# Cross-attention's mask moved from a TensorE matmul to a VectorE add, with new instruction lists

## The chip, the cores and the metric

The kernel runs on one core of a Trainium2 chip. The metric is the device time of one execution in microseconds (us). The core's engines are TensorE (PE: matmuls, with PEld for its weight loads), VectorE (DVE), ScalarE (ACT), GpSimd (POOL) and SyncE (SP, which issues most DMAs). Each engine runs its own list of instructions in a fixed order, and they wait for each other through semaphores.

## What is computed

The program is one decoder layer in float32 on x of 8 batches x 112 rows x 512 columns: latent self-attention, a layer norm, cross-attention to a context, a second norm, a mixture of experts with shared experts, a third norm. The change lies in the cross-attention:

```python
qp = q @ Wq.T
kv = latent_kv @ Wkv_expand.T
k, v = jnp.split(kv, 2, axis=-1)
...
scores = jnp.einsum('bhqd,bhkd->bhqk', qh, kh) * inv_sqrt_d
causal = jnp.tril(jnp.ones((sq, sk), dtype=bool))
scores = jnp.where(causal, scores, jnp.finfo(scores.dtype).min)
attn = jax.nn.softmax(scores, axis=-1)
out = jnp.einsum('bhqk,bhkd->bhqd', attn, vh)
```

The mask is lower triangular in query and key, so of the 375 context rows only the first 112 can be seen, and the kernel loads no more.

## The kernel before

Every float32 product is made of three matmuls, on high and low parts of both operands (`three`, `product`), so most results leave their PSUM bank twice: ACT copies the high part, and DVE subtracts it for the low part (`low`).

Both attentions work in four groups (`NG`) of four heads (`GH`). Within a group of the cross-attention there are steps, each with a kind and a number:

- `K`, `Q`, `V`, `W`: the group's keys, queries and values by halves of the batches, and the output projection by tiles of 128 rows. They share banks 6 and 7 in turn. ACT takes the high part and DVE the low part of K, Q and V; of W, DVE adds the product to `acc`. The keys then go through DMAs (`spread_keys`, L584) into `kb`, block by block for the heads.
- `S` j: the scores of batch j, 112 queries x 448 (four heads of 112 keys), in bank j % 2. PE puts the mask in first (`mask`, L1603: the identity times a bf16 mask, `identb` and `maskb`), and accumulates three matmuls on it (L1776 to L1786). DVE takes the negated maximum of each head from the bank (`row_max`, L1148), ACT makes the four exponentials from the bank into `Pt` and their sums (`probabilities`, L886). PE's step waits for the exponentials of the batch two before, since they read the same bank.
- `N` j: DVE inverts the sums, POOL multiplies `Pt` by them. `T` j: PE turns `Pt` into bank 2 + j % 2, ACT and DVE take the parts PT_hi and PT_lo. `Z` j: PE weighs the values in bank 4 + j % 2, and ACT and DVE copy the heads out to `zf` for every second batch, which POOL splits.

The order on each engine is written out by hand-readable lists (`X_PE`, `X_ACT`, `X_DVE`, `X_POOL` for the loop, `X_PRE_...` before it, `X_LAST_...` after it, `ATT_...` the same for the self-attention). `turns` runs them: a lead-in, a loop over three groups, and a last list. In the loop's lists an item that begins with `NEXT` belongs to the next group. Of group g, steps S 5 to S 7 stand at the head of an iteration and S 0 to S 4 of the next group behind them; X_LAST holds S 5 to S 7 of the last group, the output projection's rest, the second norm (STAT2, VAR2, ROOT2, ROW2), the turning of the normed rows (U2, whose low part DVE writes into `x2T_lo`) and the first units of the feed-forward (FF).

The self-attention masks otherwise: its scores come out with keys on the partitions (`G`), DVE adds a mask to them on the way to the SBUF tile `sT` (L1259), and PE turns them back into a bank (its `S`), where maximum and exponentials read them as above. After its last S, `sT` lies unused.

Of the kernel before, what the change touches and what calls it, by code (L numbers as in the profile page):

```python
# [20 lines left out]
P = 128  # L21
# [90 lines left out]
def ln_part(i, r):  # L112
# [26 lines left out]
    ("SB", 1), ("S", 0), ("G", 1), ("Q", 2, 1), ("G", 2), ("S", 1), ("B", 0), ("SB", 2), ("B", 1), ("T", 0), ("S", 2),  # L139
    ("Q", 3, 1), ("B", 2), ("Z", 0), ("T", 1), ("G", 3), ("G", 4), ("Z", 1), (NEXT, "SA", 0), ("S", 3), ("S", 4),  # L140
    ("T", 2), ("G", 5), (NEXT, "O", 0), ("B", 3), ("Z", 2), (NEXT, "SA", 1), ("S", 5), (NEXT, "E", 0), ("T", 3),
    ("G", 6), ("W", 0), (NEXT, "A", 0), ("G", 7), (NEXT, "SA", 2), ("T", 4), (NEXT, "R", 0), ("Z", 3), ("W", 1),
    (NEXT, "E", 1), (NEXT, "A", 1), ("S", 6), ("T", 5), ("Z", 4), ("S", 7), ("W", 2), (NEXT, "A", 2), ("Z", 5),
# [20 lines left out]
ATT_POOL = [
    ("N", 0), ("N", 1), ("N", 2), ("N", 3), ("N", 4), (NEXT, "O", 0), (NEXT, "R", 0), ("N", 5), ("N", 6), ("N", 7),
# [15 lines left out]
ATT_LAST_DVE = [  # L181
# [7 lines left out]
ATT_LAST_POOL = [  # L189
    ("N", 0), ("N", 1), ("N", 2), ("N", 3), ("N", 4), ("LK",), ("KZ",), ("N", 5), ("N", 6), ("CX",), ("N", 7), ("L",)]  # L190
# [1826 lines left out]
```

## Time and profile before

| | us |
|---|---|
| median of 3 runs | 839.01 (838.66 to 839.76) |
| the profiled execution | 837.5 |
| its span, first to last instruction | 835.7 |
| PE busy | 816.4 |
| DVE busy | 530.9 |
| ACT busy | 456.7 |
| POOL busy | 241.1 |

The profile comes from one execution of its own, whose time stands in the second row; times in it are counted from the span's start. Busy time is the time in which an engine has an instruction under way. Matmuls overlap: one of 448 columns lasts about 0.37 us and the next begins 0.2 us after it, so durations can't be summed to a path. The chain of work that ended last goes back from the program's end, at each step to what released it, and counts each moment once. The cross-attention runs from about 323 to 446 us.

### The profile page before, as it was taken

Reading aid. Unit: us, or ns where it says so; the run is one execution under the profiler, and the core shown is the slowest. Engines: PE = TensorE matmul, PEld = TensorE weight load, DVE = VectorE, ACT = ScalarE, POOL = GpSimd, SP = SyncE. Lnnn points to the kernel's source line nnn. Section 1 sums busy time; section 2 is a strip of 40 time slices with the busy share of each in tenths; the row PEclk is TensorE's granted clock in tenths of the full one; section 3 lists DMA queues with packets and bytes.
Section 4 is the critical chain, followed back from the end, with each engine's and each line's share of the span. In section 5 each row is a group of like instructions: output and inputs, shape, how many; then the busy total and the mean of one; then the engine's idle time right before and its main releaser. Section 6 shows DMA issues by size and latency. Waiting matters only on the chain.

```text
span 835.7 us, 13323 instructions
## 1 busy us (share of the span) xinstructions
PE 816.4 (98%) x4270; PEld 698.3 (84%) x4270; DVE 530.9 (64%) x994; ACT 456.7 (55%) x1189; POOL 241.1 (29%) x284
## 2 busy tenths in 40 slices
PE   7999999999999999999999999999999999999997
PEld 5887888888888888888867788888889888888885
DVE  4657746854854777778797566355655656656466
ACT  6427445643743666887786524254746737557050
POOL 0142311231132141655562005312332332320520
PEclk9999999999999999999999999999999999999999
DMA  9113413241260343312220306444555645634522
GB/s 347 66 45 114 179 56 85 92 168 41 72 230 17 83 163 93 88 41 58 56 74 1 101 3 226 150 125 140 190 181 173 227 140 176 211 131 139 141 73 89
DMA packets 42749, 99.99 MB, mean 120 GB/s; under 512 B 16016, under 2 KB 24080, under 8 KB 41584
## 3 DMA queue, kind: packets, MB, share of 16 engines
q1 hardware_dynamic: 31648, 61.62, 23.1%
q0 software_dynamic: 11056, 37.79, 13.9%
q8 instruction: 27, 0.44, 0.2%
q14 instruction: 18, 0.15, 0.1%
HBM read 71.59 MB, written 20.97 MB: 111 GB/s over the span
## 4 chain that ended last, share of the span: by engine, by line
PE 89%; DVE 4%; ACT 3%; issue 1%; DMA 1%; SPq 1%; DVEq 0%; ACTq 0%
PE ps L1553 71%; PE ps L1716 4%; PE ps L1900 2%; PE ps L1574 2%; PE ps L1613 2%; PE ps L1890 2%; PE ps L1724 1%; PE ps L1784 1%; ACT Pt L890 1%; DMA kb<-kx 1%; PE ps L1902 1%; SPq L589 1%; DVE stats L1173 1%; PE ps L1568 1%; PE ps L1605 0%
## 5 line engine op out<-in xcount | busy, mean ns | idle before, releaser
L645 POOL TENSOR_TENSOR Pt<-Pt,rowinv 112x448 f32<-112x448 f32 x64 | 59.6, 936 | 169.2 <-DVE rowinv L1157 169.0
L890 ACT ACTIVATE Pt<-ps,negmax 112x112 f32<-112x112 f32 x256 | 87.2, 358 | 26.9 <-DVE negmax L1150 26.4
L1553 PE MATMUL ps<-x2T_hi,ws_hi 128*128 128x448 f32 x256 | 95.3, 372 | 1.6 <-DVE x2T_lo L1094 1.6
L1553 PE MATMUL ps<-x2T_hi,ws_lo 128*128 128x448 f32 x256 | 93.6, 366 | 0.0
L1553 PE MATMUL ps<-x2T_lo,ws_hi 128*128 128x448 f32 x256 | 93.6, 365 | 0.0
L1553 PE MATMUL ps<-w_hi,h_hi 128*128 128x512 f32 x224 | 89.9, 401 | 0.0
L1021 ACT ACTIVATE hf<-ps,b 128x448 f32<-128x448 f32 x64 | 40.6, 634 | 88.0 <-PE ps L1553 87.3
L1553 PE MATMUL ps<-w_hi,h_lo 128*128 128x512 f32 x224 | 88.5, 395 | 0.0
L1553 PE MATMUL ps<-w_lo,h_hi 128*128 128x512 f32 x224 | 88.4, 395 | 0.0
L1094 DVE TENSOR_TENSOR h_lo<-hf,h_hi 128x448 fp32r<-128x448 f32 x64 | 39.9, 623 | 45.8 <-ACT h_hi L1022 45.6
L1439 DVE TENSOR_TENSOR acc<-ps,acc 128x512 f32<-128x512 f32 x56 | 38.6, 689 | 45.0 <-PE ps L1553 45.0
L769 POOL DMA_INDIRECT wg<-in_wtab,ix_i x29 | 31.0, 1069 | 112.0 <-DVE ix_i L1424 61.2
L1553 PE MATMUL ps<-qkT_hi,wa_hi 128*128 128x448 f32 x144 | 54.2, 377 | 1.3 <-DVE wa_lo L1097 0.6
L819 ACT ACTIVATE PT_hi<-ps 112x448 fp32r<-112x448 f32 x64 | 34.8, 545 | 37.2 <-PE ps L1613 37.1
L1167 DVE TENSOR_TENSOR acc<-ps,acc 128x512 f32<-128x512 f32 x56 | 38.6, 689 | 25.8 <-PE ps L1553 25.7
L890 ACT ACTIVATION_READ_ACCUMULATOR Pt<-ps,negmax 112x1 f32 x256 | 53.7, 210 | 0.0
L1553 PEld LDWEIGHTS ps<-x2T_hi,ws_hi 128*128 128x128 f32 x256 | 48.1, 188 | 6.4 <-POOL ws_lo L653 2.0
L1553 PE MATMUL ps<-qkT_hi,wa_lo 128*128 128x448 f32 x144 | 52.6, 366 | 0.0
L1553 PE MATMUL ps<-qkT_lo,wa_hi 128*128 128x448 f32 x144 | 52.6, 365 | 0.0
L1553 PEld LDWEIGHTS ps<-x2T_lo,ws_hi 128*128 128x128 f32 x256 | 48.2, 188 | 4.3
L1553 PEld LDWEIGHTS ps<-x2T_hi,ws_lo 128*128 128x128 f32 x256 | 48.1, 188 | 4.1
L1553 PEld LDWEIGHTS ps<-w_hi,h_lo 128*128 128x128 f32 x224 | 42.1, 188 | 10.1
(289 smaller groups left out, 2212.3 us busy)
## 6 DMA issues: line engine op xcount, KB each, us to landing
stage<-in_wf SPq DMA_DIRECT2D x30, 513.0 KB, 4.2
rows_in<-in_zeros SPq DMA_DIRECT2D x30, 256.0 KB, 5.5
xs<-rows_in POOLq DMA_DIRECT2D x29, 256.0 KB, 4.3
rows_out<-yb POOLq DMA_DIRECT2D x29, 256.0 KB, 2.7
stage<-in_wb SPq DMA_DIRECT2D x4, 1280.0 KB, 5.7
stage<-in_wa SPq DMA_DIRECT2D x8, 512.0 KB, 4.4
qr<-ro_hi SPq DMA_DIRECT2D x64, 56.0 KB, 1.9
qr<-ro_lo SPq DMA_DIRECT2D x64, 56.0 KB, 1.9
```

Source lines behind the costliest of these rows:

```text
L645: nc.gpsimd.tensor_tensor(p, p, rowinv[0:S, b % 2, :].unsqueeze(2).broadcast_to([S, GH, S]), ALU.mult).then_inc(norm_done, 1)
L769: return pool.indirect_dma_start(dst, None, table, bass.IndirectOffsetOnAxis(ap=index, axis=0))
L819: return nc.scalar.activation(dst, src, ACT.Copy, **kw)
L890: last = nc.scalar.activation(Pt[0:S, b % 2, h * S:(h + 1) * S], ps[0:S, b % 2, h * S:(h + 1) * S], ACT.Exp, bias=negmax[0:S, b % 2, h:h + 1],
L1021: nc.scalar.activation(hf[:, q % 4, :], ps[:, q % 3, 0:HALF], ACT.Gelu, bias=bias)
L1094: return nc.vector.tensor_tensor(dst, src, f32(hi), ALU.subtract)
L1167: nc.vector.tensor_tensor(acc[:, t, :], ps[:, 6 + at.bank, :], acc[:, t, :], ALU.add)\
L1439: V.tensor_tensor(acc2[:, t, :], ps[:, 3 + m % 2, :], (acc2 if n else acc)[:, t, :], ALU.add)\
L1553: ins = mm(dst, w, x, start=start and i == 0, stop=stop and i == len(ops) - 1, skip_group_check=not (start and stop))
L1574: ins = mm(ps[0:S, b, :], w, x, start=k == 0 and i == 0, stop=k == KD - 1 and i == 2, skip_group_check=True)
L1613: ins = nc.tensor.transpose(ps[0:S, 2 + b % 2, h * S:(h + 1) * S], Pt[0:S, b % 2, h * S:(h + 1) * S], ident[0:S, 0:S])
L1716: ins = mm(heads(bank[0:S, 0:GH * S]), w, x, start=i == 0, stop=i == len(ops) - 1)
```

## The change

The mask matmul and its bf16 constants go. PE's three score matmuls now begin the accumulation themselves. A new function adds a float32 mask (`maskq`, loaded from DRAM) on DVE as the scores leave their bank for the half j % 2 of `sT`; a new semaphore, `x_masked`, tells PE that the bank is free and DVE's maximum that the tile is written. Maximum and exponentials read `sT`. The add waits for the scores and for the exponentials of the batch two before, which read the same half of `sT`.

```diff
+            def masked_scores(g, m, b):
+
+                dve.wait_ge(sc_done, m + 1)
+                dve.wait_ge(exp_done, m + 1)
+                nc.vector.tensor_tensor(sT[0:S, b % 2, :].rearrange("p (h k) -> p h k", h=GH),
+                                        ps[0:S, b % 2, 0:GH * S].rearrange("p (h k) -> p h k", h=GH),
+                                        maskq[0:S, :].unsqueeze(1).broadcast_to([S, GH, S]), ALU.add)\
+                    .then_inc(x_masked, 1)
+                dve.wait_ge(x_masked, 2 + B * g + b + 1)
+                row_max(m, b, sT)
+
-            def row_max(m, b):
+            def row_max(m, b, scores):
                 dve.wait_ge(sc_done, m + 1)
                 nc.vector.tensor_reduce(negmax[0:S, b % 2, :],
-                                        ps[0:S, b % 2, 0:GH * S].rearrange("p (h k) -> p h k", h=GH),
+                                        scores[0:S, b % 2, 0:GH * S].rearrange("p (h k) -> p h k", h=GH),
...
-                                                ps[0:S, b % 2, h * S:(h + 1) * S], ACT.Exp,
+                                                scores[0:S, b % 2, h * S:(h + 1) * S], ACT.Exp,
...
-                    pe.wait_ge(exp_done, m + j + 1)
+                    if isinstance(g, int) and g == 0 and j < 2:
+                        pe.wait_ge(exp_done, m + j + 1)
+                    pe.wait_ge(x_masked, B * g + j + 1)
...
-                    mask(ps[0:S, j % 2, 0:GH * S], maskb, identb)
...
-                        ins = mm(ps[0:S, j % 2, 0:GH * S], w, x, start=False, stop=i == 2,
-                                 skip_group_check=True)
+                        ins = mm(ps[0:S, j % 2, 0:GH * S], w, x, start=i == 0, stop=i == 2)
...
-            for dst, name in ((ident, "ident"), (maskf, "mask"), (wnorm, "wnorm")):
+            for dst, name in ((ident, "ident"), (maskf, "mask"), (maskq, "maskq"), (wnorm, "wnorm")):
...
-            act.wait_ge(c_ld, 64)
-            copy(identb[0:S, :], ident[0:S, 0:S])
-            copy(maskb[0:S, :], maskf[0:S, :]).then_inc(const_done, 1)
...
-                pe.wait_ge(const_done, 1)
...
+    o["maskq"] = np.where(np.arange(P)[:, None] < np.arange(S), f(-3.0e38), f(0))
```

All the lists of both attentions, for PE, ACT, DVE and POOL, are written anew, save those of the self-attention's lead-in. Two of their lines, of the loop of the cross-attention:

```diff
 X_ACT = [
-    ("S", 4), ("Z", 1), ("T", 3), (NEXT, "L"), ("S", 5), (NEXT, "K", 0), ("X",), ("T", 4), ("S", 6), ("Z", 3),
+    ("S", 4), ("Z", 1), (NEXT, "L"), ("T", 3), ("X",), (NEXT, "K", 0), ("S", 5), ("T", 4), (NEXT, "Q", 0), ("S", 6),
...
 X_PE = [
-    ("Z", 1), ("S", 5), ("T", 3), ("S", 6), ("Z", 2), (NEXT, "K", 0), ("Z", 3), ("T", 4), (NEXT, "Q", 0), ("T", 5),
+    ("Z", 1), ("S", 5), ("T", 3), ("S", 6), (NEXT, "K", 0), ("Z", 2), ("T", 4), ("S", 7), (NEXT, "Q", 0), ("Z", 3),
```

What stands in a row on the engines, in the program as built (a name in brackets is a semaphore that the instruction waits for). PE at the head of an iteration of the cross-attention's loop, its first score step (S 5), before (Z 1 ends with the first two rows):

```order
L1553 MATMUL ps<-PT_lo,vN_hi 128x448
L1553 MATMUL ps<-PT_hi,vN_lo 128x448
L1777 REGISTER_ALU
L1778 ISA [waits exp_done]
L1779 REGISTER_ALU [waits kb_ld1]
L1605 MATMUL ps<-identb,maskb 112x448 [waits x_Q_free]
L1784 MATMUL ps<-kb,qx_hi 112x448 x2
L1784 MATMUL ps<-kb,qx_lo 112x448
```

The same place now, where `x_masked` is told by DVE's add:

```order
L1562 MATMUL ps<-PT_lo,vN_hi 128x448
L1562 MATMUL ps<-PT_hi,vN_lo 128x448
L1782 REGISTER_ALU
L1783 ISA [waits x_masked]
L1784 REGISTER_ALU [waits kb_ld1]
L1788 MATMUL ps<-kb,qx_hi 112x448 [waits x_Q_free]
```

The mask matmul is gone, and the step waits for an add of DVE where it waited for exponentials of ACT.

DVE in the same loop, from the maximum of S 5 to that of S 6, before:

```order
L1150 TENSOR_REDUCE negmax<-ps 112x4 [waits sc_done]
L1160 REGISTER_ALU
L1094 TENSOR_TENSOR PT_lo<-ps,PT_hi 112x448 [waits pt_hi]
L1293 ISA
L1094 TENSOR_TENSOR kx<-ps,kx 128x448 [waits x_K_hi]
L1156 REGISTER_ALU
L1157 RECIPROCAL rowinv<-rowsum 112x4 [waits exp_done]
L1150 TENSOR_REDUCE negmax<-ps 112x4 [waits sc_done]
```

And now:

```order
L1150 TENSOR_TENSOR sT<-ps,maskq 112x448 [waits exp_done,sc_done]
L1154 REGISTER_ALU
L1159 TENSOR_REDUCE negmax<-sT 112x4 [waits sc_done,x_masked]
L1169 REGISTER_ALU
L1092 TENSOR_TENSOR PT_lo<-ps,PT_hi 112x448 [waits pt_hi]
L1302 ISA
L1092 TENSOR_TENSOR kx<-ps,kx 128x448 [waits x_K_hi]
L1165 REGISTER_ALU
L1166 RECIPROCAL rowinv<-rowsum 112x4 [waits exp_done]
L1150 TENSOR_TENSOR sT<-ps,maskq 112x448 [waits exp_done,sc_done]
L1154 REGISTER_ALU
L1159 TENSOR_REDUCE negmax<-sT 112x4 [waits sc_done,x_masked]
```

The order of the other work is the same here; an add stands ahead of each maximum, and the maximum waits for it.

DVE in the tail, behind the first two rows of the second norm, up to the low part of x2T for which the feed-forward waits, before:

```order
L1316 COPY zf<-ps 32x112 [waits zs_lo,z_done]
L1316 COPY zf<-ps 32x112
L1173 BN_STATS stats<-acc 128x6 [waits x_W_free]
L1094 TENSOR_TENSOR x2T_lo<-ps,x2T_hi 128x4x128 [waits lt_hi] x2
L1167 TENSOR_TENSOR acc<-ps,acc 128x512 [waits acc_ld,job_done]
L1094 TENSOR_TENSOR x2T_lo<-ps,x2T_hi 128x4x128 [waits lt_hi] x2
```

And now:

```order
L1176 TENSOR_TENSOR acc<-ps,acc 128x512 [waits acc_ld,job_done]
L1203 TENSOR_SCALAR acc<-acc,mv,rstd 128x512 [waits ln_inv]
L1092 TENSOR_TENSOR x2T_lo<-ps,x2T_hi 128x4x128 [waits lt_hi] x4
L1176 TENSOR_TENSOR acc<-ps,acc 128x512 [waits acc_ld,job_done] x2
L1182 BN_STATS stats<-acc 128x6 [waits x_W_free] x3
```

One statistics step and one output add moved behind the four low parts.

## Rows read from the trace of the kernel before

**Rows 1.** The page's first part: busy us (share) and instructions of each engine.

```profile
PE 816.4 (98%) x4270; PEld 698.3 (84%) x4270; DVE 530.9 (64%) x994; ACT 456.7 (55%) x1189; POOL 241.1 (29%) x284
```

**Rows 2.** The chain that ended last: shares of the span by engine.

```profile
PE 89%; DVE 4%; ACT 3%; issue 1%; DMA 1%; SPq 1%; DVEq 0%; ACTq 0%
```

**Rows 3.** Stretches: length, then busy PE, PEld, DVE, ACT, POOL, clock, DMA, GB/s.

```profile
316.00:338.60 22.60, 22.60 (x139) 19.38 (x137) 17.65 (x39) 16.85 (x55) 7.37 (x8) 1.00 0.37 97
...
367.40:395.80 28.40, 28.20 (x165) 24.45 (x164) 21.71 (x46) 21.69 (x89) 16.01 (x21) 1.00 0.24 55
...
424.20:446.60 22.40, 18.65 (x90) 12.98 (x88) 20.84 (x50) 16.35 (x55) 15.26 (x26) 0.92 0.22 69
```

**Rows 4.** Groups of PE: count | busy us, mean ns | idle us before, releaser.

```profile
L1605 PE MATMUL ps<-identb,maskb 112*112 112x448 bf16 x32 | 11.5, 360 | 0.7 <-DMA kb<-kx 0.7
```

**Rows 5.** The chain in order of time, third iteration: start us, us, what.

```profile
415.15 0.19 PE ps L1605
415.34 0.62 PE ps L1784 x3
415.96 0.38 PE ps L1613 x4
```

**Rows 6.** Groups of DVE, whole program, columns as in rows 4.

```profile
L1094 DVE TENSOR_TENSOR h_lo<-hf,h_hi 128x448 fp32r<-128x448 f32 x64 | 39.9, 623 | 45.8 <-ACT h_hi L1022 45.6
...
L1150 DVE TENSOR_REDUCE negmax<-ps 112x4 f32<-112x448 f32 x64 | 39.2, 613 | 2.6 <-PE ps L1784 1.7 <-PE ps L1724 0.5
...
L1094 DVE TENSOR_TENSOR qa_lo<-ps,qa_hi 128x448 fp32r<-128x448 f32 x32 | 20.0, 624 | 35.0 <-ACT qa_hi L819 34.6
...
L1259 DVE TENSOR_TENSOR sT<-ps,maskf 112x448 f32<-112x448 f32 x32 | 19.6, 614 | 2.8 <-PE ps L1716 2.3
...
L1157 DVE RECIPROCAL rowinv<-rowsum 112x4 f32<-112x4 f32 x64 | 11.1, 174 | 18.2 <-ACT Pt L890 17.2
L1316 DVE COPY zf<-ps 32x224 f32<-32x224 f32 x28 | 11.0, 393 | 0.9 <-PE ps L1553 0.3
```

**Rows 7.** Timeline of DVE, two places: start us, us, instruction.

```profile
372.68 0.59 DVE L1150 TENSOR_REDUCE negmax<-ps 112x4 f32<-112x448 f32 x1
373.19 0.61 DVE L1094 TENSOR_TENSOR PT_lo<-ps,PT_hi 112x448 fp32r<-112x448 f32 x1
...
439.40 0.17 DVE L1186 RECIPROCAL rstd<-rstd 128x4 f32<-128x4 f32 x1
439.60 0.16 DVE L1188 SCALAR_TENSOR_TENSOR minus<-mv,rstd 128x4 f32<-128x4 f32 x1
```

**Rows 8.** Waits from 338.6 to 424.2: us in total, times, longest.

```profile
DVE rowinv L1157 <- ACT Pt L890: 9.1, 10, 1.5
...
DVE kx L1094 <- ACT kx L819: 5.1, 6, 1.5
```

**Rows 9.** Groups of ACT, whole program, columns as in rows 4.

```profile
L819 ACT ACTIVATE wx_hi<-stage 128x512 fp32r<-128x512 f32 x8 | 5.1, 637 | 0.0
L819 ACT ACTIVATE vN_hi<-ps 112x512 fp32r<-112x512 f32 x8 | 4.8, 597 | 0.2 <-PE ps L1553 0.2
...
L819 ACT ACTIVATE qx_hi<-ps 128x448 fp32r<-128x448 f32 x8 | 4.4, 545 | 0.7 <-PE ps L1553 0.6
```

**Rows 10.** Timeline of PE at the feed-forward's start; in brackets the idle time before.

```profile
446.57 0.45 PE L1553 MATMUL ps<-x2T_hi,ws_hi 128*128 128x448 f32 x1 [1.61 <-DVE x2T_lo L1094]
```

**Rows 11.** Timeline of DVE in the tail.

```profile
442.62 0.69 DVE L1173 BATCH_NORM_STATS2 stats<-acc 128x6 f32<-128x512 f32 x1
...
444.55 0.68 DVE L1167 TENSOR_TENSOR acc<-ps,acc 128x512 f32<-128x512 f32 x1
```

**Rows 12.** Waits of PE from 60 to 316, the largest: columns as in rows 8.

```profile
PE ps L1716 <- DVE qa_lo L1094: 1.1, 1, 1.1
```

**Rows 13.** Timeline of ACT and of DVE at the start.

```profile
14.72 0.30 ACT L819 ACTIVATE identb<-ident 112x112 bf16<-112x112 f32 x1 [0.30 <-DMA tab<-in_tab]
...
19.13 0.20 DVE L1115 RECIPROCAL rinv<-ss_root 112x8 f32<-112x8 f32 x1 [2.47 <-ACT ss_root L848]
```

More of the change, by code:

```diff
@@ L138 @@
 ATT_PE = [
[L139 to L143, printed above, removed]
@@ new lines @@
+    ("T", 2), (NEXT, "O", 0), (NEXT, "E", 0), (NEXT, "SA", 0), ("T", 3), ("S", 5), ("G", 6), ("Z", 2),
+    (NEXT, "SA", 1), ("W", 0), ("T", 4), ("G", 7), ("Z", 3), (NEXT, "A", 0), ("S", 6), ("SB", 2), ("Z", 4),
+    (NEXT, "R", 0), (NEXT, "A", 1), ("W", 1), ("W", 2), ("T", 5), (NEXT, "SB", 0), (NEXT, "E", 1), ("S", 7), ("Z", 5),
+    (NEXT, "A", 2), (NEXT, "O", 1), (NEXT, "Q", 0, 0), ("T", 6), (NEXT, "Q", 1, 0), ("W", 3), (NEXT, "Q", 2, 0),
+    ("T", 7), ("Z", 6), (NEXT, "Q", 3, 0), ("W", 4), (NEXT, "R", 1), (NEXT, "G", 0), ("Z", 7), (NEXT, "Q", 0, 1),
@@ new lines @@
+    (NEXT, "E", 0), ("T", 3), ("Z", 1), ("S", 4), (NEXT, "O", 0), ("T", 4), ("Z", 2), ("S", 5), ("Z", 3),
+    (NEXT, "A", 0), (NEXT, "O", 1), (NEXT, "R", 0), (NEXT, "A", 1), ("Z", 4), ("S", 6), ("T", 5), (NEXT, "A", 2),
+    ("S", 7), (NEXT, "Q", 0, 0), (NEXT, "Q", 1, 0), ("Z", 5), (NEXT, "SB", 0), ("T", 6), (NEXT, "Q", 2, 0),
+    (NEXT, "R", 1), ("Z", 6), (NEXT, "E", 1), ("T", 7), (NEXT, "Q", 3, 0), (NEXT, "Q", 0, 1), ("Z", 7),
+    (NEXT, "Q", 1, 1)]
+ATT_DVE = [
+    ("S", 0), ("G", 1), ("SB", 1), ("N", 0), ("Q", 2, 1), ("G", 2), ("SB", 2), ("B", 0), ("S", 1), ("B", 1), ("S", 2),
+    ("T", 0), ("N", 1), ("Q", 3, 1), ("B", 2), ("T", 1), ("G", 3), ("N", 2), ("G", 4), ("S", 3), (NEXT, "SA", 0),
+    ("B", 3), ("G", 5), ("N", 3), ("S", 4), ("T", 2), (NEXT, "R", 0), ("Z", 0), (NEXT, "O", 0), (NEXT, "E", 0),
+    ("Z", 1), ("T", 3), ("S", 5), ("N", 4), (NEXT, "SA", 1), ("G", 6), (NEXT, "SA", 2), ("W", 0), ("G", 7), ("Z", 2),
+    ("T", 4), (NEXT, "A", 0), ("Z", 3), ("N", 5), (NEXT, "A", 1), ("W", 1), ("S", 6), ("W", 2), ("T", 5), ("N", 6),
+    (NEXT, "E", 1), (NEXT, "A", 2), ("S", 7), (NEXT, "O", 1), (NEXT, "Q", 0, 0), ("N", 7), ("Z", 4),
+    (NEXT, "Q", 1, 0), (NEXT, "SB", 0), ("W", 3), ("Z", 5), ("T", 6), (NEXT, "Q", 2, 0), (NEXT, "Q", 3, 0), ("T", 7),
+    ("Z", 6), ("W", 4), (NEXT, "G", 0), (NEXT, "Q", 0, 1), ("W", 5), ("Z", 7), (NEXT, "R", 1), (NEXT, "Q", 1, 1),
+    ("W", 6)]
@@ L211 @@
-    ("W", 5), ("W", 6)]
+    ("Z", 1), ("S", 5), ("T", 3), ("S", 6), (NEXT, "K", 0), ("Z", 2), ("T", 4), ("S", 7), (NEXT, "Q", 0), ("Z", 3),
+    ("T", 5), (NEXT, "K", 1), (NEXT, "V", 0), (NEXT, "S", 0), ("Z", 4), ("T", 6), (NEXT, "S", 1), ("W", 0), ("Z", 5),
+    (NEXT, "S", 2), ("T", 7), (NEXT, "S", 3), (NEXT, "Q", 1), ("W", 1), ("Z", 6), (NEXT, "T", 0), ("Z", 7), ("W", 2),
+    (NEXT, "T", 1), ("W", 3), (NEXT, "S", 4), ("W", 4), (NEXT, "V", 1), ("W", 5), (NEXT, "Z", 0), (NEXT, "T", 2),
+    ("W", 6)]
@@ L223 @@
+    (NEXT, "S", 3), ("Z", 7), ("W", 2), ("W", 3), (NEXT, "T", 0), (NEXT, "N", 2), ("W", 4), (NEXT, "S", 4),
+    (NEXT, "V", 1), (NEXT, "N", 3), (NEXT, "T", 1), ("W", 5), ("W", 6)]
 X_POOL = [
-    (NEXT, "LK"), ("N", 4), (NEXT, "L"), ("Z", 1), ("N", 5), ("Z", 3), ("X",), ("N", 6), ("N", 7), ("Z", 5),
-    (NEXT, "N", 0), (NEXT, "N", 1), (NEXT, "N", 2), ("Z", 7), (NEXT, "N", 3)]
+    (NEXT, "LK"), ("N", 4), (NEXT, "L"), ("N", 5), ("X",), ("Z", 1), ("N", 6), ("N", 7), ("Z", 3), (NEXT, "N", 0),
+    (NEXT, "N", 1), ("Z", 5), ("Z", 7), (NEXT, "N", 2), (NEXT, "N", 3)]
@@ L334, in build @@
         eps = sb("eps", [P, 2])
-        warm = sb("warm", [P, 1])
+        warm = sb("warm", [P, 2])
         minus = sb("minus", [P, TT])
@@ L343, in build @@
         both = ctx.enter_context(ExitStack())
-        identb = sb("identb", [P, S], BF16, at=both)
-        maskb = sb("maskb", [P, S], BF16, at=both)
+        maskq = sb("maskq", [P, S], at=both)
         maskf = sb("maskf", [P, S], at=both)
@@ L825, in _ @@
             act.wait_ge(one_set, 3)
-            nc.scalar.activation(warm[:, :], one[:, :], ACT.Sqrt)
+            nc.scalar.activation(warm[:, 0:1], one[:, :], ACT.Sqrt)
             for k in range(KD):
@@ L874, in function_ready @@
             def function_ready(func):
-                nc.scalar.activation(warm[:, :], one[:, :], func)
+                at = 0 if func == ACT.Sqrt else 1
+                nc.scalar.activation(warm[:, at:at + 1], one[:, :], func)
             def split_l(g):
@@ L884, in turned, with probabilities @@
                      ps[:, TURN_BANK[i][t], :].rearrange("p (c s) -> p c s", c=KD)).then_inc(lt_hi, 1)
-            def probabilities(m, b):
+            def probabilities(m, b, scores):
                 act.wait_ge(max_done, m + 1)
@@ L1097, in low_scaled @@
                 return nc.vector.scalar_tensor_tensor(dst, src, scale, f32(hi), ALU.mult, ALU.subtract)
-            for s_, n in ((pt_free, 2), (z_free, 2), (fw_lo, 4), (h_lo_done, 4),
+            for s_, n in ((pt_free, 2), (z_free, 2), (x_masked, 2), (fw_lo, 4), (h_lo_done, 4),
                           (y_free, 2), (a_free["W"], 1), (x_free["W"], 1)):
@@ L1601, in heads @@
                 return ap.rearrange("p (h s) -> p h s", h=GH)
-            def mask(dst, w, x):
-                mm(heads(dst), w[0:S, :], x[0:S, :].unsqueeze(1).broadcast_to([S, GH, S]), start=True,
-                   stop=False, skip_group_check=True)
             def transposes(m, b):
```

74 lines of the change are left out of this document (28 added, 46 removed), and 50 rows, old and new, of tables (ATT_LAST_ACT, ATT_LAST_DVE, ATT_LAST_PE, X_LAST_ACT).

## The prediction

> **What bounds the kernel now.** I read the engine totals first: TensorE (PE) is busy 816.4 of 835.7 us, VectorE (DVE) 64% of it [rows 1]. The chain of work that ended last agrees: 89% of it is PE [rows 2]. So an instruction taken off PE can shorten the program, and one added to DVE is free only where DVE has room. The change touches the cross-attention stage, so the table of stretches comes next [rows 3]. The stage has a lead-in (316.0 to 338.6 us, five of the 32 batch steps), three iterations of a loop (28.8, 28.4 and 28.4 us, eight steps each; the middle one is shown) and a tail (424.2 to 446.6, three steps). In the loop PE is busy 28.20 of 28.40 us and DVE 21.71, so PE sets its length and DVE has 6.7 us free. In the tail PE is busy 18.65 of 22.40 and DVE 20.84: there DVE leads and PE waits. These two stretches are the argument.
>
> **What the mask costs PE.** By duration a mask matmul is 360 ns [rows 4], but matmuls overlap, so I take the chain, which counts only the time that each adds: 0.19 us for the mask, 0.62 for the three score matmuls behind it [rows 5]. Removed: 32 x 0.19 = 6.1 us of PE, 8 x 0.19 = 1.5 in an iteration. That is a gain only where PE stays the bound.
>
> **What the mask costs DVE.** The new add has a twin in the old trace: self-attention's mask add, also 112x448, from a bank plus a mask into the same tile, at 614 ns. The maximum behind it now reads SBUF and waits for the add. DVE's reads cost the same here: a subtraction of 448 columns takes 623 ns with both sources in SBUF and 624 with one in a bank, so I leave the maximum at 613 [rows 6]. The wait between dependent instructions is priced by a reciprocal at 439.40 that lasts 0.17 and whose reader starts at 439.60: 0.03 us. Independent neighbours overlap instead: the maximum at 372.68 lasts 0.59 and the next instruction starts 0.51 later, 0.08 early [rows 7]. So a step costs DVE 0.614 + 0.03 = 0.64 us more, up to 0.72 if it also loses one overlap. Eight steps: 5.2 us (5.8 at most).
>
> **The loop.** PE's new floor is 28.4 - 1.5 = 26.9 us. DVE's new busy time is 21.7 + 5.2 = 26.9. Two engines with equal work, each in a fixed order, cannot hide each other's waits, so the question is how much of DVE's 6.7 us of waiting survives. In the three iterations it waited 9.1 us for exponentials and 5.1 for the high part of the keys (kx) [rows 8]. The new lists go after both. ScalarE (ACT) now copies the keys ahead of batch 5's four exponentials, PE makes the keys one product earlier, and a score step no longer waits for the exponentials of the batch two before, only for its add, so scores can run further ahead.
>
> What is left I add up along the lists. PE, from Z 1 on, with 0.62 for a product of three, 0.38 for four transposes [rows 5] and 12 x 0.205 = 2.45 for a Q: it comes to Z 2 after Z 1, S 5, T 3, S 6, K 0 at 2.9 us, and is through Q 0 after Z 2, T 4, S 7 and Q 0 at 7.0; with ACT's copy of 0.545 [rows 9] the Q is ready for DVE at 7.5. DVE, with 0.80 for a Z (two copies), 0.20 for a reciprocal [rows 6], 0.54 for a low part (0.62 less the overlap) and 1.17 for a masked step, has 5.7 us of list ahead of that Q, so it runs 1.8 behind PE. Its low part for Z 2 is then ready at 1.5 + 1.8 = 3.3: PE waits 0.4. In the same way I find 0.4 at T 4 (a normalisation) and 0.5 at the next S 0, where the spread of the keys was waited for before, 0.7 in all [rows 4]; these are partly one wait. I estimate 0.8 us per iteration: **27.7 us**, a gain of 0.7, 2.1 over three. Bounds: 26.9 (no wait, -4.5) and 29.6 (DVE keeps the 1.7 us an iteration for the keys and a third of the 3.0 for exponentials, +3.6). I stay nearer to the lower end because the two largest waits are those that the lists shorten.
>
> The exponentials now read SBUF. ACT's copies of 512 columns take 637 ns from SBUF and 597 from a bank [rows 9]: 40 ns more, over 32 exponentials 1.3 us an iteration. ACT is busy 21.69 of 28.40 [rows 3], so 23.0 of 27.7 covers it; without cover it costs those 1.3. The Trainium skill (VectorE: DVE Perf Modes, section on the TRN2 errata) speaks against this half of the change and for the other: it gives ScalarE a fixed 224 cycles from SBUF against 172 from PSUM, and VectorE 58 against 120. An estimate from that page is 43 ns more per exponential, with which the two copies agree, and 65 ns less per maximum, which the two subtractions do not show. By the page's figure for the maximum an iteration would have 0.5 us more room on DVE, and if half of that counts, the whole would come out 0.8 lower.
>
> **The lead-in.** Five masks leave PE: 0.95 us. DVE is busy 17.65 of 22.60 there [rows 3] and takes 3.2 more, which fits, but the first steps are a chain (score, add, maximum, exponentials, normalisation, transposes) that is 0.64 longer with little work beside it. I take -0.6 (-0.95 to +0.6).
>
> **The tail.** PE's saving is worth nothing here: it waits 1.61 us for DVE's last low part of x2T before the feed-forward starts at 446.57 [rows 10]. DVE gets three adds, 3 x 0.64 = 1.9 us. The new list puts one statistics step (0.69) and one output add (0.68) [rows 11] behind that low part, which takes 1.4 away. I take +0.6 (-1.4 if the adds fall into DVE's 1.6 us of idle, +1.9 if the moved pair saves nothing).
>
> **Self-attention and the start.** The lists of the self-attention are new too, with no work added. PE's waits there come to 2.4 us from 60 to 316, in five entries; the largest, 1.1 for a low part of Q [rows 12], stays, because the steps ahead of it stand as they stood. A masked score, for which PE waits after it, now stands ahead of a weight split on DVE. I take -0.3 (-1.3, all but that one, to +1.0 by as much the other way). At the start two ACT copies go, and one more load of a mask joins the queue ahead of the tables; DVE first uses these at 19.13, behind a square root of ACT [rows 13], 4 us after ACT's old copy at 14.72, which waited for the last of the tables to land. So zero either way; without that cover one issue, 0.5 us. The wait for the old constants stood at the first score of self-attention, 40 us after they were made: zero.
>
> **The sum.** -0.6 - 2.1 + 0.6 - 0.3 = -2.4 us. The profiled execution took 837.5 (span 835.7), so it would take 835.1; the median of the runs is 839.0, 1.5 above it, and I take the same difference from that: **836.6 us**.
>
> **The rivals.**
> 1. Full gain: DVE's waits vanish in its fuller list, the loop runs at 26.9, the lead-in gains all, the tail comes out even: -4.5 - 0.95 - 0.3 = -5.8, 833.2 us. For it: DVE's waits are for ACT and PE, which both come earlier. Against it: no room is left on either engine, and no stretch of the old trace has DVE full.
> 2. Swallowed: the loop comes to 28.2, the tail to +1, self-attention to nothing: -0.6 - 0.6 + 1.0 = about 0, 839 us. For it: the equal sums; what leaves PE comes back as waits for DVE.
> 3. Slower: DVE becomes the bound of the loop. Its list holds a step's add and maximum behind a wait for the scores, and all that is queued behind them (low parts, output adds that free banks, copies of z) waits too. It decides once more than 1.5 us of DVE's 6.7 survive in an iteration, since 26.9 + 1.5 is the old 28.4. With 2.7 kept it is 29.6: +3.6, tail +1.9, the rest -0.6: +4.9, 843.9 us. With 2.0 kept it is some 841.
> 4. The masks were hidden, so nothing is saved: the chain shows them in line between products [rows 5], so this has no chance of its own beside 2.
>
> **How the numbers follow.** A chance of 0.42 for the forecast (834.5 to 837.3), 0.13 for full gain, 0.25 for swallowed, 0.20 for slower. A measurement of this kernel can tell about 0.2%, 1.7 us, from no change. So faster 0.55, same 0.25, slower 0.20. The range leaves out the part of the full gain below 833.2 and the half of the slower case above 841.0.
>
> **What would show it.** Right: iterations of 27 to 28 us with PE and DVE both busy above 95%; maxima on sT near 613 ns and adds near 614; no idle on DVE ahead of kx; the feed-forward's first matmul about 2 us before 446.6. Wrong in the loop: an iteration at or above 28.4 with PE idle ahead of transposes, Z products or scores, released by DVE. Wrong on costs: a step well above 0.64, or exponentials that make ACT the last to release. Wrong on self-attention: a cross-attention that starts more than 1 us from where it starts now.

## The result, and the profile after

The changed kernel takes **836.91 us** (median of 10 runs, 836.61 to 837.36); the kernel before took 838.74 in the same sessions (10 runs, 837.18 to 839.76). The ratio is 0.9981, with a 95% interval of 0.9972 to 0.9989. That is 0.3 us from the forecast, but, as the rest shows, by misses of opposite sign. The profiled execution took 836.77 us (span 835.2), against 837.5 (835.7) before: it shows 0.7 us of the 1.8. Three executions of over 1100 us, one each of the kernel before, of e4 and of e12, are left out of the ratios and ranges below; the medians hardly move with them.

The first part of the page and its chain by engine, changed kernel ([rows 1, 2] before):

```profile
PE 812.3 (97%) x4238; PEld 694.8 (83%) x4238; DVE 551.6 (66%) x1026; ACT 458.1 (55%) x1187; POOL 244.2 (29%) x284
PE 84%; DVE 6%; issue 4%; ACT 3%; POOL 3%; DMA 0%; DVEq 0%; POOLq 0%
```

DVE is busy 20.7 us more, PE 4.1 less, and PE's share of the chain falls from 89% to 84%.

The stretches of the cross-attention, cut at marks that every trace has: the first product on the normed x, the first product of Z 1 (where an iteration begins; the prediction cut some 0.5 us later), and the feed-forward's first. Columns as in [rows 3], changed kernel:

```profile
323.44:338.26 14.82, 13.76 (x87) 11.99 (x86) 12.60 (x27) 12.91 (x46) 7.56 (x8) 1.00 0.47 129
338.26:367.16 28.90, 27.99 (x158) 22.92 (x156) 26.38 (x55) 23.10 (x90) 16.86 (x21) 1.00 0.25 56
367.16:395.14 27.98, 27.49 (x156) 23.02 (x156) 25.93 (x54) 22.51 (x89) 16.01 (x21) 1.00 0.24 56
395.14:423.71 28.57, 28.11 (x160) 23.72 (x159) 26.47 (x55) 23.03 (x93) 16.06 (x21) 1.00 0.20 41
423.71:446.18 22.47, 17.59 (x86) 13.13 (x84) 21.26 (x51) 17.11 (x56) 12.31 (x20) 0.92 0.22 68
```

All kernels of this study by the same marks (us):

| kernel | lead-in | the three iterations | tail | median |
|---|---|---|---|---|
| before | 14.4 | 29.0, 28.4, 28.4 | 22.8 | 838.7 |
| **changed** | 14.8 | 28.9, 28.0, 28.6 | 22.5 | 836.9 |
| e4: before, no mask | 14.0 | 29.0, 28.0, 28.2 | 23.5 | 838.3 |
| e2: old mask, new lists | 16.2 | 34.8, 34.1, 34.9 | 22.5 | 857.0 |
| e3: new mask, old lists | 16.2 | 32.8, 32.1, 32.1 | 25.5 | 854.0 |
| e5: thin add | 14.6 | 27.4, 26.8, 27.4 | 21.5 | 831.8 |
| e6: thin add, load put back | 14.9 | 29.2, 28.3, 28.9 | 22.7 | 837.1 |
| e7: old self-attention lists | 14.9 | 28.8, 28.0, 28.6 | 22.0 | 837.5 |
| e8: add and maximum in one | 14.8 | 27.9, 27.2, 27.8 | 22.2 | 834.4 |
| e9: one for all heads | 14.7 | 27.7, 27.1, 27.6 | 21.8 | 833.1 |

So 4.6 us of matmuls (24 masks of 0.19) left the loop, and the loop is 0.3 us shorter. What took their place stands in the chain of the second iteration (start us, us, what), changed kernel:

```profile
379.84 0.10 ACT Pt L888
379.97 0.06 DVE rowinv L1166
...
380.14 0.64 DVE sT L1150
...
381.34 0.62 DVE sT L1150
...
382.52 0.61 DVE PT_lo L1092
...
384.00 0.69 DVE acc L1176
...
386.98 0.68 DVE acc L1176
387.66 0.54 DVE sT L1150
...
389.71 0.70 DVE acc L1176
390.41 0.23 issue
390.64 0.47 PE ps L1562
```

From 379.97 to 390.41 the chain runs through DVE alone; "issue" is time in which the engine waited for nothing that the profile shows. PE works through this time too, but at its end its output product W 4 waits for a bank, which the add of W 2 has to empty:

```profile
390.64 0.47 PE L1562 MATMUL ps<-wx_hi,zx_hi 128*128 128x512 f32 x1 [0.47 <-DVE acc L1176]
```

DVE's waits over the three iterations (total, times, longest; [rows 8] before) are nearly gone, as the new lists meant it:

```profile
DVE rowinv L1166 <- ACT Pt L888: 3.3, 7, 0.8
...
DVE qx_lo L1095 <- ACT qx_hi L819: 0.7, 3, 0.3
...
DVE kx L1092 <- ACT kx L819: 0.2, 1, 0.2
```

9.1 us for exponentials became 3.3, and 5.1 for keys 0.2. DVE has its add's work in place of them.

### The profile page after: what moved, and what is told of

The parts are those of the page before. It is cut to its first block, busy times and chain, and to the rows that moved or that the text cites. A ratio compares the mean times of both kernels' runs of the same rounds, so it can differ in the third digit from the quotient of the medians.

```text
span 835.2 us, 13390 instructions
## 1 busy us (share of the span) xinstructions
PE 812.3 (97%) x4238; PEld 694.8 (83%) x4238; DVE 551.6 (66%) x1026; ACT 458.1 (55%) x1187; POOL 244.2 (29%) x284
## 4 chain that ended last, share of the span: by engine, by line
PE 84%; DVE 6%; issue 4%; ACT 3%; POOL 3%; DMA 0%; DVEq 0%; POOLq 0%
PE ps L1562 68%; PE ps L1719 3%; PE ps L1903 2%; PE ps L1583 2%; PE ps L1617 2%; PE ps L1893 2%; ACT Pt L888 1%; PE ps L1727 1%; POOL Pt L645 1%; DVE sT L1150 1%; DVE acc L1176 1%; PE ps L1905 1%; PE ps L1788 1%; DVE PT_lo L1092 1%; DVE zf L1325 1%
## 5 line engine op out<-in xcount | busy, mean ns | idle before, releaser
L645 POOL TENSOR_TENSOR Pt<-Pt,rowinv 112x448 f32<-112x448 f32 x64 | 62.5, 980 | 193.9 <-DVE rowinv L1166 193.4
L888 ACT ACTIVATE Pt<-ps,negmax 112x112 f32<-112x112 f32 x128 | 43.5, 358 | 15.4 <-DVE negmax L1159 15.4
L888 ACT ACTIVATE Pt<-sT,negmax 112x112 f32<-112x112 f32 x128 | 47.9, 378 | 4.3 <-DVE negmax L1159 4.1
```

The costliest lines, as they stand in the source:

```text
L645: nc.gpsimd.tensor_tensor(p, p, rowinv[0:S, b % 2, :].unsqueeze(2).broadcast_to([S, GH, S]), ALU.mult).then_inc(norm_done, 1)
L888: last = nc.scalar.activation(Pt[0:S, b % 2, h * S:(h + 1) * S], scores[0:S, b % 2, h * S:(h + 1) * S], ACT.Exp, bias=negmax[0:S, b % 2, h ...
```

## The experiments

**Mechanism and lists, one without the other.** e2 puts the new lists into the kernel before, whose PE still makes the mask and whose step waits for the exponentials; e3 puts the mechanism of DVE into the old lists. Two of the many list lines, as e2 changes them and e3 changes them back:

```diff
 X_PE = [
-    ("Z", 1), ("S", 5), ("T", 3), ("S", 6), ("Z", 2), (NEXT, "K", 0), ("Z", 3), ("T", 4), (NEXT, "Q", 0), ("T", 5),
+    ("Z", 1), ("S", 5), ("T", 3), ("S", 6), (NEXT, "K", 0), ("Z", 2), ("T", 4), ("S", 7), (NEXT, "Q", 0), ("Z", 3),
```

> The mask stays a matmul of PE and the maximum and exponentials read the bank, as before; only the lists of both attentions are the new ones. Theory A (the new lists pay only for room on DVE, and PE, which keeps its 28.2 us of work an iteration, sets the loop again): loop iterations of 28.4 us, tail 0.4 shorter than before, in all 838.3, ratio 0.999 to 1.000. Rival B (the lists themselves bring the 1.8 us, the mask nothing): 837, ratio 0.998.

> The mask is added by DVE as in the changed kernel, in the lists of before. Theory A (DVE has the add's 5.2 us more an iteration and keeps the old lists' waits for exponentials and keys, 2 to 3 us of them): iterations of 29 to 30 us, tail 1 to 2 longer, in all 841 to 844, ratio 1.003 to 1.006. Rival B (order matters little, the two mechanisms cost the same): 837 to 839, ratio 0.998 to 1.000.

Measured: e2 856.95 us, ratio 1.021 (1.0196 to 1.0225); e3 853.97, 1.0182 (1.0168 to 1.0197). Both theories missed e2 by 18 us or more, and e3 is 10 worse than the worse of its two. The waits of the loop in e2 (all of PE's) and in e3 (three rows of DVE and ACT):

```profile
PE ps L1607 <- ACT Pt L892: 12.0, 9, 2.0
```

```profile
ACT Pt L887 <- DVE negmax L1158: 21.8, 17, 2.1
...
DVE rowinv L1165 <- ACT Pt L887: 11.4, 13, 1.6
...
DVE kx L1091 <- ACT kx L818: 5.4, 6, 1.6
```

In e2 PE waits for the exponentials that must leave the bank before its mask may enter; an iteration then takes 34 to 35 us. The granted clock is 0.95 in each of them, 1.00 in the other kernels' iterations, so a part of the 6 us more may be the clock. The new lists let scores run ahead, and it is the add on DVE, which empties the bank early, that allows it here. In e3 DVE keeps every wait of [rows 8] (9.1 and 5.1 before, 11.4 and 5.4 now) and has the add on top, so ACT waits 21.8 us for maxima. Each half of the change costs 15 to 18 us without the other, so a price for one of them alone says little of both.

**What the mask was worth on PE.** e4 takes the mask matmul out of the kernel before:

```diff
-                    mask(ps[0:S, j % 2, 0:GH * S], maskb, identb)
...
-                        ins = mm(ps[0:S, j % 2, 0:GH * S], w, x, start=False, stop=i == 2,
-                                 skip_group_check=True)
+                        ins = mm(ps[0:S, j % 2, 0:GH * S], w, x, start=i == 0, stop=i == 2)
```

> The kernel before without the mask matmul: the mask is left out, nothing takes its place, and the first score matmul begins the accumulation. It prices what leaves PE. Theory A (0.19 us a step, all of it on the path in lead-in and loop): loop iterations of 26.9 to 27.1 us, lead-in 0.9 shorter, tail the same, in all 833 to 834, ratio 0.994. Rival B (what leaves PE comes back as waits of PE for transposes and products even with no load added to DVE): iterations of 27.8 or more, 836 to 837, ratio 0.998.

Measured: 838.34 us, ratio 0.999 (0.9981 to 0.9999). Rival B, and by more than it said: with all masks gone, and nothing in their place, the loop gains 0.5 us and the program 0.8. Its second iteration shows why (chain: start us, us, what):

```profile
371.11 0.86 ACT Pt L890 x5
...
372.19 0.56 ACT kx L819
...
372.78 0.64 DVE kx L1094
...
373.44 0.60 SPq L589
...
374.08 0.61 SPq L589
...
375.39 2.42 DMA kb<-kx
...
377.85 0.86 PE ps L1783 x3
```

The keys of the next group go from their bank through ACT, DVE, the issues of SP and a DMA of 2.4 us before PE may make its next scores. The trace of the kernel before has the same chain in the same iteration:

```profile
371.46 0.57 ACT kx L819
372.05 0.64 DVE kx L1094
372.70 0.60 SPq L589
...
374.65 2.49 DMA kb<-kx
377.14 0.04 issue
377.19 0.40 PE ps L1605
```

There it already set PE's step at 377.19, and from 367.8 to 377.2, a third of the iteration, the chain did not touch PE. Three of the eight steps, S 5, S 6 and S 7 (their masks start at 367.58, 368.76 and 376.02), lie beside it, so that their masks could not count; and behind the rest of PE's work stand, in e4's chain, exponentials, output copies and POOL's normalisations, which had been only some tenths shorter.

**DVE's load, or the longer way of a step.** e5 shortens the add to 8 columns and leaves every wait; e6 puts the time back as a second maximum that nobody reads:

```diff
-                nc.vector.tensor_tensor(sT[0:S, b % 2, :].rearrange("p (h k) -> p h k", h=GH),
...
+                nc.vector.tensor_tensor(sT[0:S, b % 2, 0:8], ps[0:S, b % 2, 0:8], maskq[0:S, 0:8], ALU.add)\
...
                 row_max(m, b, sT)
+                nc.vector.tensor_reduce(load[0:S, :], sT[0:S, b % 2, :].rearrange("p (h k) -> p h k", h=GH), AX, ALU.max)
```

> The changed kernel with an add of 8 columns in place of 448: all waits and lists stay, DVE has 0.5 us less per step (4.2 in an iteration of 25.9 busy). The mask and the scores are left out of what maximum and exponentials read. Theory A (DVE's load sets the second half of each iteration, from the normalisation of S 7 to the output adds): PE becomes the bound, iterations of 27.0 to 27.5 us, 832.5 to 834, ratio to before 0.993 to 0.995. Rival B (a chain of latencies through ACT, POOL and the keys' DMAs stands right behind PE, as in the kernel before without its mask, where the loop gained only 0.2 an iteration): iterations of 28.0 or more, 836, ratio 0.997.

> As the run with the thin add, and a second maximum of the same tile (0.61 us) behind the first, written to a tile that nobody reads: DVE's load is back, but not on a step's own way from scores to exponentials. Left out as there. Theory A (the load counts, wherever it stands in DVE's list): as the changed kernel, 28.3 to 28.6 us an iteration, 836.5 to 837.5. Rival C (the longer way from scores to exponentials counts, not the load): as with the thin add, 27.0 to 27.5 an iteration, 833.

Measured: e5 831.82 us, ratio 0.9913 (0.9899 to 0.9926); e6 837.08, 0.998 (0.9971 to 0.999). Theory A in both, e5 0.7 beyond its faster end. The second iteration of e5, and of e6 (columns as in [rows 3]):

```profile
365.51:392.31 26.80, 26.80 (x156) 22.93 (x156) 22.70 (x54) 22.52 (x89) 16.04 (x21) 1.00 0.26 59
```

```profile
367.00:395.32 28.32, 27.68 (x156) 22.96 (x156) 26.49 (x62) 22.52 (x89) 16.07 (x21) 1.00 0.24 56
```

Without the load PE is busy for the whole 26.80 us: that is PE's floor, which the prediction put at 26.9. With it back, though off the step's own way, the iteration is 0.3 us longer than in the changed kernel (28.3 against 28.0) and the whole as slow (837.1 against 836.9). So the work on DVE eats the gain, and not the later exponentials. It also shows the worth of the lists together with a bank that is emptied early: with the thin add they reach the floor, which e4, with the old lists and the old wait for exponentials, did not (28.0).

As e5 has the same list of PE as the changed kernel, the starts of its matmuls show where the time goes. From the last product ahead of S 2 to S 3, first the changed kernel, then e5:

```profile
380.43 0.37 PE L1562 MATMUL ps<-PT_hi,vN_lo 112*128 112x448 f32 x1
...
382.01 0.66 PE L1788 MATMUL ps<-kb,qx_hi 128*112 128x448 f32 x2
```

```profile
378.82 0.36 PE L1560 MATMUL ps<-PT_hi,vN_lo 112*128 112x448 f32 x1
...
379.97 0.64 PE L1786 MATMUL ps<-kb,qx_hi 128*112 128x448 f32 x2
```

That is 1.58 us against 1.15: S 2 and S 3 start 0.06 us after the end of DVE's adds for S 0 and S 1 (380.14 and 381.34 in the chain above). From the last product of S 4 to W 4 it is 0.84 (389.80 to 390.64) against 0.20. These two places make 1.07 of the 1.18 us between the two iterations; the first falls into gaps of PE so short that its busy time covers them.

**The self-attention's lists.** e7 is the changed kernel with the `ATT_...` lists of before; the first rows that differ:

```diff
 ATT_PE = [
-    ("S", 0), ("G", 1), ("SB", 1), ("Q", 2, 1), ("G", 2), ("S", 1), ("B", 0), ("B", 1), ("T", 0), ("S", 2),
+    ("SB", 1), ("S", 0), ("G", 1), ("Q", 2, 1), ("G", 2), ("S", 1), ("B", 0), ("SB", 2), ("B", 1), ("T", 0), ("S", 2),
```

> The changed kernel with the self-attention's lists of before. The traces give the new ones 0.2 us (predicted 0.3). Theory A (the lists there are worth that, and no more): 837.1, ratio 0.998. Rival B (the 1.1 us by which the medians differ more than the profiled executions lie in the self-attention): 838, and executions that spread over 2.5 us as those of before, not over 0.8.

Measured: 837.46 us, ratio 0.998 (0.9971 to 0.9989), runs from 836.66 to 838.1. That is between the two theories, nearer to A by the time, and with a spread of 1.4 us between theirs. The intervals don't tell it from the changed kernel; the traces do: from the self-attention's first score product to the lead-in's first product the changed kernel takes 259.9 us, e7 and the kernel before 260.2.

**Less work on DVE.** e8 lets one instruction per head add the mask and take the maximum; e9 one for all four heads, with one shift per row. First e8's edit, then what e9 has in place of its loop:

```diff
+                for h in range(GH):
+                    cols = slice(h * S, (h + 1) * S)
+                    ins = nc.vector.tensor_tensor_reduce(out=sT[0:S, b % 2, cols], in0=ps[0:S, b % 2, cols],
+                                                         in1=maskq[0:S, :], scale=-1.0, scalar=3.0e38,
+                                                         op0=ALU.add, op1=ALU.min,
+                                                         accum_out=negmax[0:S, b % 2, h:h + 1])
+                ins.then_inc(max_done, 1)
...
-                    pe.wait_ge(x_masked, B * g + j + 1)
+                    pe.wait_ge(max_done, m + j - 1)
```

```diff
+                nc.vector.tensor_tensor_reduce(out=heads(sT[0:S, b % 2, :]), in0=heads(ps[0:S, b % 2, 0:GH * S]),
+                                               in1=maskq[0:S, :].unsqueeze(1).broadcast_to([S, GH, S]),
+                                               scale=-1.0, scalar=3.0e38, op0=ALU.add, op1=ALU.min,
+                                               accum_out=negmax[0:S, b % 2, 0:1]).then_inc(max_done, 1)
```

> Add and maximum in one instruction per head: four of 112 columns, each writes the negated masked scores and their smallest value, which is the negated maximum; the exponentials read them with scale -1, and PE's next step in the bank waits for the maximum. A pair of full instructions takes 1.17 us of DVE a step now. Theory A (DVE's load sets the second half of an iteration): if the four take 0.8 us together, 3 us an iteration leave DVE, 27.2 an iteration and 833.5, ratio 0.993 to 0.995; if they take 1.4 or more, iterations of 29 and 839 or more. Rival B (latencies, not load): 836 to 837 either way.

> As the run with add and maximum in one, but one instruction of 448 columns a step: its smallest value serves all four heads as the shift of the softmax (the same result as long as the heads' maxima lie within some 80 of each other). Theory A (DVE's load sets the time): in the run before a step cost DVE 0.80 us (four starts 0.195 apart), now 0.61 to 0.70, against 0.64 with the thin add: iterations of 27.2 to 27.4 us, 831.8 to 833, ratio 0.992 to 0.993. Rival B (with 27.6 an iteration PE's 26.9 and the waits for keys and exponentials bound the loop already): 834, as with four.

Measured: e8 834.35 us, ratio 0.994 (0.9926 to 0.9954); e9 833.08, 0.9934 (0.992 to 0.9947). Theory A in both, by size a little less than it asked (833.5 and at most 833). e8 is some 2.6 us faster than the changed kernel and computes the same, the best version found that asks nothing more of the data; e9 asks that the heads' maxima lie near each other. The new instructions in e8, and in e9 (groups, columns as in [rows 6]):

```profile
L1153 DVE CUSTOM_DVE_ANT_0 sT<-ps,maskq 112x112 f32<-112x112 f32 x128 | 27.2, 270 | 2.2 <-PE ps L1790 1.6
...
L1153 DVE DVE_READ_ACCUMULATOR2_ANT negmax<- 112x1 f32 x128 | 10.6, 83 | 0.0
```

```profile
L1152 DVE CUSTOM_DVE_ANT_1 sT<-ps,maskq 112x448 f32<-112x448 f32 x32 | 19.6, 620 | 2.3 <-PE ps L1788 1.8
```

DVE's busy time in the second iteration and its length: 25.9 and 28.0 in the changed kernel, 23.5 and 27.2 in e8, 21.8 and 27.1 in e9, 22.7 and 26.8 in e5. The load is worth less and less as PE's floor comes near, and it is not all that counts: e9 has less of it than e5 and an iteration 0.25 longer. PE loses that at S 2, which starts 0.50 us after the product ahead of it (379.28 to 379.78, in e5 0.21), 0.06 after the end of DVE's instruction for S 0 (379.10, 620 ns), which must have left the bank.

**Why the medians differ more than the traces.** e1, e10 and e11 are the kernel before again.

> The kernel before, unchanged, for a second trace of it. The medians of ten runs differ by 1.8 us between the two kernels, the two profiled executions by only 0.7 (837.5 and 836.8). Theory A (the profiled execution of before was one of its shorter ones, and its executions differ among themselves by about 2 us in one stretch): ratio to itself 1.000, a time of 837.5 to 839.5, and one stretch of the trace other by 0.5 to 2 us. Rival B (the executions differ evenly, by the clock or by noise spread over the program): no stretch other by more than 0.3 us.

> One more trace of the kernel before. Both traced executions of it had a span of 835.7 us, its other ones 835.3 to 838.4 with a middle near 837. Theory A (its executions differ in one stretch): a span near 837 and one stretch longer by about 1 us. Rival B (the traced execution is always one of the short ones): 835.7 again, and the place stays unseen.

> The same once more, with the same two theories: a span near 837 with one stretch longer, or 835.7 again.

Measured: e1 839.21 us, ratio 1.0003 (0.9993 to 1.0012). Spans of the four traces of before: 835.7, 835.7, 836.2, 837.1. All agree from the first score product to the tail within 0.2 us. e1 leaves its question open, as its trace is as short as the first. The 836.2 (e10) began its scores 0.5 later, and the 837.1 (e11) has a tail of 24.1 us in place of 22.8, as theory A asked. Traces of other runs show that the start varies by more, with the same instructions: the first score product comes at 63.4 to 63.9 us in the four of before and at 64.6 and 64.3 in e4 and e12, which start as it does; at 63.6 in the changed kernel and at 65.2 in e7, which starts as that does. The tail by pieces (columns as in [rows 3]; the granted clock stands behind POOL's busy time), first kernel before as in the table, then e11:

```profile
438.00:442.00 4.00, 3.73 (x11) 2.42 (x12) 3.85 (x13) 2.35 (x6) 0.51 (x3) 0.57 0.00 0
442.00:446.00 4.00, 2.97 (x18) 2.14 (x18) 3.90 (x8) 2.54 (x6) 3.08 (x5) 1.00 0.00 0
```

```profile
438.00:442.00 4.00, 2.43 (x10) 1.39 (x10) 3.86 (x14) 2.25 (x5) 0.57 (x2) 1.00 0.01 2
442.00:446.00 4.00, 3.87 (x16) 3.64 (x17) 2.75 (x6) 2.85 (x7) 3.10 (x6) 0.57 0.00 0
```

In the first the clock is at its lower level, 1.2 GHz, for most of 438 to 442 us, where PE waits for DVE anyway (e10, whose clock does not fall, has the same tail of 22.8); in e11 for most of 442 to 446, where PE makes the output products whose adds stand in DVE's list ahead of the last low parts of x2T. DVE is then busy 2.75 of 4 us, and the feed-forward starts 1.3 later. So e12 puts those low parts ahead, as the changed kernel does, and changes nothing else:

```diff
-    ("W", 4), ("Z", 7), ("STAT2", 4), ("U2", 0), ("U2", 1), ("W", 5), ("U2", 2), ("U2", 3), ("W", 6), ("STAT2", 5),
+    ("W", 4), ("Z", 7), ("U2", 0), ("U2", 1), ("U2", 2), ("U2", 3), ("W", 5), ("W", 6), ("STAT2", 4), ("STAT2", 5),
```

> The kernel before with one list changed: at the end of the cross-attention DVE takes the last two low parts of x2T ahead of the last two output adds, and one statistics step goes behind them, as the changed kernel has it; the mask and all other lists stay. In the three traces of before at hand the tail takes 22.8, 22.8 and 24.1 us; in the long one the granted clock falls to half at 442 to 445.7 us, while PE makes the output products whose adds stand ahead of the low parts, in the others earlier or not at all. Theory A (that order gives the spread, and with it about 1 us of the median): tail of 21.4 to 22.2 us, median 837 to 837.7, its executions within 1.5 us of each other. Rival B (the spread comes from elsewhere, DVE's work there is only put off): median 838.3 to 839, spread as before (over 2.5 us).

Measured: 838.76 us, ratio 1.0002 (0.9994 to 1.0011), runs from 837.45 to 839.54. Theory A falls on the time, and the spread, 2.1 us, is neither what it asked nor what B asked. In its trace the lower clock came late again (0.50 from 440 to 446 us), and the tail took 22.9 us, not 24.1; but the second half of the norm, which waits for what was put behind, now makes PE wait 1.2 us at 456.95:

```profile
456.95 0.66 PE L1640 MATMUL ps<-ident,acc 128*128 128x128 f32 x4 [1.19 <-DVE acc L1194]
```

The changed kernel has no such wait: its list also puts one more unit of the feed-forward ahead of that turning. Which of before's executions have the late fall, and how much of the 1.1 us it makes, stays open: one trace of four shows it. The mean granted clock of each execution limits the clock's part: of 78 executions of before, the 18 with the lowest (0.995 or less) have a median span of 837.8 us, the other 60 one of 836.9, against 835.4 in the changed kernel. So a lower clock goes with the longest executions, but most of the gap is there without it.

## Why the prediction was right in its number and wrong in its parts

| term | forecast | measured in the traces |
|---|---|---|
| lead-in | -0.6 | +0.4 |
| loop | -2.1 | -0.3 |
| tail | +0.6 | -0.4 |
| self-attention | -0.3 | -0.3 |
| start | 0 | +0.15 |
| behind the tail | none | -0.3, and +0.2 at the very end |
| sum | -2.4 | -0.5 of the span, -0.7 of the time |
| from the profiled execution to the median | +1.5, as before | +0.14 |

- **"89% of it is PE"** is where the loop's term went wrong first. The share holds for the program; in the second iteration of the loop PE's lines have 68% of the chain (the four that begin with PE below), the rest runs mainly through DVE, ACT and the keys' DMAs:

```profile
by line: PE ps L1553 47.1%; PE ps L1784 10.5%; DMA kb<-kx 8.6%; PE ps L1613 6.7%; SPq L589 6.3%; PE ps L1605 4.0%; ACT Pt L890 3.5%; issue 3.5%; DVE kx L1094 2.2%; DVE PT_lo L1094 2.2%; ACT kx L819 2.0%; DVE negmax L1150 1.9%; DVE zf L1316 
```

  "Removed: 32 x 0.19 = 6.1 us of PE" is the right price, as e5 shows (PE busy 26.80 of 26.80, where 26.9 was worked out), but "a gain only where PE stays the bound" was applied to the whole loop, and e4 shows that with the old lists it holds for almost none of it.
- **DVE's price** held: two steps that follow each other start 1.20 us apart (380.14 and 381.34 in the chain above), against 0.51 for a maximum alone [rows 7], so 0.69 more, where 0.64 was taken and 0.72 was the bound. Its busy time came out at 25.9, not 26.9, since busy time counts an overlap once. And DVE was without work for 2.05 us of the second iteration, where some 0.8 were forecast.
- **"I estimate 0.8 us per iteration: 27.7 us"** is the step that failed: 28.5 on the mean. I added up both lists only over the head of an iteration, where I expected PE to wait for Z 2, T 4 and S 0. Hardly any of these waits came; PE lost 0.43 us at S 2 and S 3 and 0.64 at W 4 instead. DVE falls behind in the second half, from S 0 to the output adds, where its list holds the adds of four steps with everything else and PE has little to hide it. What I had named as rival 2, that what leaves PE comes back as waits for DVE, is what the loop does. Rival 3 is what the mechanism does in the old lists (e3: 32 to 33 us). Rival 4, which had no chance of its own, holds for a part: [rows 5] shows one mask that lay in the chain, but three of an iteration's eight lay beside it.
- **The exponentials** cost what was worked out, 40 ns more each from SBUF, if starts are read: the four of a step start 0.37 us apart here (371.23 to 372.34), 0.33 before (370.13 to 371.13). Durations alone show 20:

```profile
L888 ACT ACTIVATE Pt<-ps,negmax 112x112 f32<-112x112 f32 x128 | 43.5, 358 | 15.4 <-DVE negmax L1159 15.4
L888 ACT ACTIVATE Pt<-sT,negmax 112x112 f32<-112x112 f32 x128 | 47.9, 378 | 4.3 <-DVE negmax L1159 4.1
```

  ACT's cover held (22.5 of 28.0 us). The Trainium skill (VectorE: DVE Perf Modes, section on the TRN2 errata) gives ScalarE 52 cycles more from SBUF, by the estimate made before 43 ns; these starts agree. Its smaller fixed cost of VectorE on SBUF did not show, and the measurement decides: the maximum takes 620 ns from `sT`, 614 from the bank before.

```profile
L1159 DVE TENSOR_REDUCE negmax<-sT 112x4 f32<-112x448 f32 x25 | 15.5, 620 | 0.9
L1150 DVE TENSOR_TENSOR sT<-ps,maskq 112x448 f32<-112x448 f32 x24 | 14.7, 614 | 0.1
```

- **The lead-in** came out near the slow end of its bounds: a first step's chain is longer, as said, and e4 shows that the five masks were worth 0.35 there and not 0.95.
- **The tail** had the right mechanism and the wrong size. In the old lists the tail is 2.7 us longer with the adds (e3), where 1.9 was named; the new list gives back 3.0, not 1.4. Of this the feed-forward's wait shows 1.0, 1.39 in e3 (1.61 in [rows 10]) and 0.43 below, as all four low parts stand ahead of both output adds; where the rest lies is not shown. The tails are not at one clock either: the granted clock is 0.87 in e3's, 0.92 in this one, and 1.00 in e7's, which has the same lists and takes 22.0 in place of 22.5.

```profile
446.18 0.44 PE L1562 MATMUL ps<-x2T_hi,ws_hi 128*128 128x448 f32 x1 [0.43 <-DVE x2T_lo L1092]
```

- **"I take the same difference from that"**, the 1.5 us between profiled execution and median, was no property of the program. The traced execution of before was one of its shorter ones (spans of 835.3 to 838.4 in the others), that of the changed kernel an ordinary one (835.0 to 835.8). This miss of 1.4 us and that of 1.7 in the sum, as much as the loop's, nearly cancel, so that the number came out within 0.3 us is luck. By the medians the change brought 1.8 us where 2.4 were forecast, but the traces place only 0.7 of it in the program.
- **The start**: the +0.15 in the table is not the change's, as the start differs by up to 1.75 us from trace to trace.

## What to carry to other kernels

Read the chain inside the stage that a change touches: a share over the whole program hides that a third of an iteration runs beside the busiest engine, and work taken off that engine pays only down to the next chain. Price an edit and the order written for it together; here each alone cost 15 to 18 us, and both gained 2. Where a gain is swallowed by the engine that takes the work over, shrink that engine's work and not only its waits: a pass less on DVE (e8) brought more than the change itself.

## What was not expected of the hardware

A DVE instruction that adds and reduces takes 620 ns over 448 columns, as long as the add alone (614), so the maximum came free; over 112 columns it takes 270, and four follow each other 0.195 us apart, with 83 ns for each result's read-out beside them. And the granted clock falls in the same tail at different places in executions of one program: at 438 us, at 442, or in one trace (e10, PE busy 2.44 of 4 us from 438 to 442, as in e11 with 2.43) not at all, with tails of 22.8, 24.1 and 22.8 us. What decides it, the busy times ahead of it do not show.
